# Four fp32 products of zeros on TensorE between the transposes of x and the products with Wx

### What is the reference?

```python
def lstm_forward(x, h0, Wx, Wh, b):          # x (8,512,256), h0 (8,256), Wx, Wh (256,1024)
    xW = jnp.einsum('ntd,dg->ntg', x, Wx) + b
    def step(carry, xw_t):
        prev_h, prev_c = carry
        a = xw_t + prev_h @ Wh
        i, f, o = sigmoid of the first three quarters of a; g = tanh of the last
        next_c = f * prev_c + i * g
        next_h = o * jnp.tanh(next_c)
        return ((next_h, next_c), next_h)
    ...
return x + lstm_forward(x, cond_1024, Wx, Wh, b)
```

### What does the change do?

After the transposes of the first block of x, TensorE waits until VectorE has copied the transposed b and until the tile of zeros is made, and then multiplies the identity by the zeros four times, 128x256 each in fp32, into the bank that held the transposed b. The second block of x is transposed into that same bank later.

```diff
+    def pe_keep_busy(pe):
+
+        pe.wait_ge(bT_copied, 1)
+        pe.wait_ge(zeros_made, 1)
+        for _ in range(4):
+            nc.tensor.matmul(BT_BANK[:, 0:W], ident[:, :], zeros[:, :], start=True, stop=True, skip_group_check=True)
...
             pe_transpose_x(pe, 0)
+            pe_keep_busy(pe)
             for b, c in UNITS:
                 if c == 0:
                     pe.wait_ge(xT_copied, b + 1)
```

### Where does the old version spend its time?

One profiled execution on the slowest core, in us unless ns is written; L12 is line 12 of the kernel. 1 busy time (PEld: TensorE's weight loads), 2 busy tenths in 40 slices (PEclk: granted clock), 3 DMA queues, 4 the chain that ended last, 5 costly groups with the idle time before them and its releaser, 6 DMA issues.

```text
span 130.6 us, 1755 instructions; the slowest of 8 cores (128.8 to 130.6 us)
## 1 busy us (share of the span) xinstructions
PE 86.6 (66%) x559; PEld 61.5 (47%) x560; DVE 102.5 (78%) x262; ACT 87.5 (67%) x192; POOL 4.9 (4%) x24
## 2 busy tenths in 40 slices
PE   6559999976555556888846395554665696796400
PEld 2247868854433334666624253332344465564300
DVE  0700342778999999999999999999999999889920
ACT  4440456969788877777775766757478878886710
POOL 7000320000000000000000000000000000000000
PEclk9999999999999999999999959999599999999975
DMA  3699000000000000000000000000000000000220
GB/s 98 155 230 298 25 0 0 5 0 0 3 0 3 0 0 0 5 0 0 0 0 0 3 5 0 0 0 0 0 0 0 0 0 0 5 5 0 80 80 5
DMA packets 3804, 3.28 MB, mean 25 GB/s; under 512 B 457, under 2 KB 3537, under 8 KB 3794
## 3 DMA queue, kind: packets, MB, share of 16 engines
q1 hardware_dynamic: 3778, 3.15, 8.4%
q10 hardware_dynamic: 16, 0.00, 0.0%
HBM read 2.63 MB, written 0.52 MB: 24 GB/s over the span
## 4 chain that ended last, share of the span: by engine, by line
DVE 57%; PE 16%; issue 11%; ACT 6%; DMA 5%; SPq 1%; DVEq 0%
DVE cell L407 25%; PE Z L743 13%; DVE S L451 8%; DVE product L395 5%; DVE H L420 5%; DMA wx<-Wx 5%; DVE H L417 4%; DVE H L413 3%; ACT tanh_cell L353 3%; ACT gates L343 1%; DVE delta L429 1%; DVE product L391 1%; PE Z L254 1%; DVE delta L434 1%; ACT tanh L353 1%
## 5 line engine op out<-in xcount | busy, mean ns | idle before, releaser
L254 PE MATMUL Z<-delta,wh_round 128*128 128x256 f16 (+1 forms) x320 | 45.1, 285 | 22.5 <-DVE delta L434 14.2
L254 PEld LDWEIGHTS Z<-delta,wh_round 128*128 128x128 f16 x320 | 29.7, 101 | 36.0 <-DVE delta L434 19.1
L343 ACT ACTIVATE gates<-Z 128x768 f16<-128x768 f32 (+1 forms) x40 | 32.1, 803 | 2.7 <-PE Z L743 2.7
L353 ACT ACTIVATE tanh_cell<-cell 128x256 f32<-128x256 f32 x28 | 11.7, 417 | 16.0 <-DVE cell L407 16.0
L337 ACT ACTIVATE gates<-Z 128x256 f32<-128x256 f32 (+1 forms) x52 | 19.1, 366 | 0.2 <-PE Z L743 0.2
L743 PE MATMUL Z<-xT,wx 128*128 128x256 f32 x64 | 17.1, 431 | 3.0 <-DMA wx<-Wx 3.0
L395 DVE TENSOR_TENSOR product<-gates 128x256 f16<-128x256 f16 (+1 forms) x40 | 13.5, 338 | 6.4 <-ACT gates L343 5.3
L743 PEld LDWEIGHTS Z<-xT,wx 128*128 128x128 f32 x64 | 13.8, 220 | 6.0 <-issue 3.8
L353 ACT ACTIVATE tanh<-cell 128x256 f16<-128x256 f32 x24 | 10.0, 416 | 7.5 <-DVE cell L407 7.5
L407 DVE TENSOR_TENSOR_SCAN cell<-gates,cell,product 128x256 f32<-128x256 f16 (+1 forms) x20 | 14.9, 744 | 0.0
L407 DVE TENSOR_TENSOR_SCAN cell<-gates,product 128x256 f32<-128x256 f16 (+1 forms) x20 | 13.7, 684 | 0.0
(11 more groups left out here) (70 smaller groups left out, 91.4 us busy)
## 6 DMA issues: line engine op xcount, KB each, us to landing
wx<-Wx SPq DMA_DIRECT2D x4, 256.0 KB, 5.9
wh<-Wh SPq DMA_DIRECT2D x2, 512.0 KB, 7.1
x_rows<-x SPq DMA_DIRECT2D x2, 256.0 KB, 5.3
out<-y_rows SPq DMA_DIRECT2D x1, 256.0 KB, 2.7
out<-y_rows SPq DMA_DIRECT2D x2, 128.0 KB, 1.8
b_rows<-b ACTq DMA_DIRECT2D x1, 4.0 KB
h0T<-h SPq DMA_DIRECT2D x1, 1.0 KB, 7.6
b_flat<-b SPq DMA_DIRECT2D x1, 4.0 KB
```

Of the source, the lines that this page charges most:

```text
L254: mm = nc.tensor.matmul(z_of(b, target, g), gate_w(w, k, g, target), moved, start=False, stop=True, skip_group_check=True)
L343: nc.scalar.activation(gate_of(tiles, b, c, I, 3), z_of(b, c, I, 3), ACT.Sigmoid, scale=DOWN).then_inc(s.gate_done[b][c], 1)
L353: nc.scalar.activation((tanh_16 if cheap else tanh_cell)[c][:, span(b)], cell[c][:, span(b)], ACT.Tanh, scale=0.5 if by_tanh else 1.0).the ...
```

### How fast was the old version?

| | us |
|---|---|
| Median of three runs | 133.03 (131.92 to 134.91) |
| Profiled execution, own time | 132.42 |
| Its span on the slowest core (0) | 130.6 |
| Spans of all cores | 128.8 to 130.6 |
| PE busy | 86.6 (66%) |
| DVE busy | 102.5 (78%) |
| ACT busy | 87.5 (67%) |

### What did the forecast say?

The prediction took TensorE to bound the front, until 25.95 us, and VectorE the later sweeps. It summed 133.0 minus 1.3 to 2.1 to about 131.4 us, range 130.0 to 133.3.

### Faster or slower?

The edit cost 0.56% of the run time.

The changed kernel took 133.25 us (median of 20 runs, 132.82 to 133.46), the kernel before 132.56 (20 runs, 131.72 to 134.91). The ratio is 1.0056, 95% interval 1.0036 to 1.0076: half a per cent slower.

A forecast was written before the change was run, and what follows sets the result against it.

The forecast's parts named there:

- The front: Kernel front: waits run through Wx's arrival, then TensorE's x·Wx products until 25.95 us, with TensorE the bound.
- The slow pace of the first 16 products: First x·Wx products: 6.32 us against 3.62 for the next 16, looking like TensorE at 1.2 GHz, then 2.4.
- The zeros: Four added 128x256 products, 0.4 us each, fill about 5.1 to 6.8 us inside the wait for Wx, delaying nothing.
- The gain is capped near 2.1 us: Products with Wx: of 2.7 us gained in full, or 1.3 if the clock rises during them, at most 2.1 arrives.
- The reason given for the cap: Last bank: ScalarE's four starts (1.66 us at 19.34) follow its tanh and can move up to about 18.5.
- The failed step: Behind the first 16 products: work moves up, the last 16 starting near 20.2 us instead of 22.3.
- The strongest rival named: Before Wx: idle 1.3 us leaves one core's clock low, 16 products take 6.3 us, time 133.0; no separate chance given.
- The later sweeps: Sweeps after the products with Wx: VectorE's, so they neither add to nor take from the gain.
- The start: Whole kernel before the change: 133.0 us, from which the predicted gain was subtracted.

### Why was the prediction wrong?

The prediction was 131.4 us, from a wait for Wx that TensorE could fill with products of zeros, so that its clock would be up when the real products with Wx begin. The kernel took 133.25 us and became 0.56% slower (interval 0.36 to 0.76%).

The main cause: the warm-up worked, and behind it TensorE's clock was lowered. In the main measurement 79 of 80 pairs of neighbouring cores had a mean granted clock of 0.78 to 0.80 instead of 0.93 to 0.96. In the profiled run it fell from 1.00 to 0.81 on every core at 12.2 to 13.3 us and never came back to 1.00. Run again later beside the kernel before, on one chip, the changed kernel had fallen and untouched cores side by side: over six runs the 24 fallen cores had a mean span of 130.85 us, the 24 untouched ones 128.21, and the kernel before, on that chip, 129.24. So the early clock gives a core 1.0 us (129.24 to 128.21), the fall takes 2.6 us (130.85 to 128.21), and as the slowest of eight cores counts, one fallen pair is enough. There was at least one in each of the changed kernel's 26 runs.

Point by point:

- The front, up to the end of the products with Wx, is TensorE's and sets the end: right. The slowest core's end of these products moved by 0.77 us (25.93 to 26.70) and its span by 1.0 us.
- The slow pace of the first 16 products (6.32 us) is the clock at 1.2 GHz and the zeros cure it: right. They took 3.82 us on the slowest core and 3.62 to 4.15 on the others. The granted clock of the profile read 1.00 at either pace, so only the durations show it.
- The zeros last 1.7 us and delay nothing: wrong. An fp32 product of this kernel is two recorded instructions, so the "16 products" were eight, and four products of zeros last up to 3.62 us, not 1.7. They ended after Wx had come, and the real products began at 8.54 us on the slowest core instead of 8.08 on the slowest before. This costs 0.46 us. It also made the rise before the real products nearly certain: with two products of zeros instead of four, 16 products still took 5.2 to 6.5 us on four of eight cores.
- The gain is capped near 2.1 us and lies between 1.3 and 2.1: without the fall it was somewhat smaller. Untouched cores gained 1.0 us on average. A kernel whose four extra products used real data lost no clock in 4 of 12 runs, and these took 130.41 to 130.89 us against 131.95 before, 1.1 to 1.5 us less. The reason given for the cap was off too. ScalarE's four starts of the last bank were to move from 19.34 to about 18.5 us at best and hold the last products; on an untouched core they came at 17.97, and its products with Wx ended at 23.40 instead of 25.93 us, 2.5 us earlier. The forecast did not miss because of this.
- The failed step: that TensorE would go on at the full pace once its clock was up, so that everything behind the first 16 products moved up unaltered. A lower clock behind them was put at nothing, without a reason. The next 16 took 4.38 us instead of 3.62 and the last 32 took 8.69 instead of 7.17, together 2.3 us lost. With the late start of 0.46 and 0.5 in the gaps between the groups that is 0.8 more than the 2.5 us won.
- The strongest rival named, a clock that stays low through the first products, did not come true. The clock did rise on every core of the profiled run, and the time was not faster for another reason.
- The later sweeps neither add nor take: nearly right, even at 0.81. From the first product of the sweeps to the end it is 104.8 us on the slowest core before and 105.1 after, since VectorE sets the pace there (busy for 31.35 of the 34 us from 26 to 60 us, TensorE for 26.73).
- The start, too, was off: the prediction set out from 133.03, the median of three runs, and 20 runs gave 132.56.

What sets off the fall is settled in part. It needs real data: with the first 16 real products replaced by zeros the clock stayed at 1.00 on all eight cores. It does not need a load at that moment: with Wh held back it fell on a core on which nothing had been loaded for two microseconds. And loads beside full-rate products don't bring it by themselves: with six loads more behind ten microseconds of zeros it fell on 1 of 12 pairs. Whether loads make it likelier stays open. It was not work as such: with zeros until 14.5 us it fell on 0 of 8 pairs.

What went with it was real data at the full rate soon after the start. Take the profiled runs of the kernel before, of the changed kernel (two of it), with Wh loaded later, with extra products of real data and with two products of zeros. In all of them the real products with Wx begin at 7 to 8.7 us. There both cores of a pair ran their first 16 products at full or nearly full rate (3.82 us or less) seven times, and all seven pairs fell; where the slower core took 4.02 us or more, 2 of 17 fell. Where the real products came at 9.2 us or later, after longer zeros, 1 of 16 fell. The lines between these groups were drawn after the runs were seen, and no run set out to test them. As far as they hold, the condition that the change was made to create is the one under which the clock fell.

One reading is that the rise of the clock and the first real data must come together on both cores of a pair, as one large step of load. With eight products of zeros, which set them 1 to 3 us further apart, 12 of 52 pairs fell against 12 of 24 on the same chip. But there the pair that fell in the profiled run was the one whose clock had risen earliest. So this reading is argued and not shown, the share itself is not steady (79 of 80 pairs in the main measurement, 12 of 24 when the changed kernel was run again on one chip), and no run measured the load itself.

In "TensorE: Matmul & The Clock Gate", section "Seeing it yourself", the Trainium skill describes a limiter that takes a die's TensorE clocks to 13/16 once three of its cores run dense products, and is set off by current and not by zeros. The level agrees (0.81), and so does the indifference to zeros. That it takes whole dies does not: fallen pairs were seen alone, with 0.794 on cores 2 and 3 and 0.920 to 0.937 on the other six. Before the run this rule was not among the prediction's rivals. The profile before showed no stretch at 0.81 that would have priced it.

### What carries over to other kernels?

A faster TensorE on all cores at once can cost more than it gives: look at the granted clock of every core after such a change, not only at the group that was meant to get faster, and at the groups behind it. Judge it by the slowest core, since one pair that loses 19% of its clock takes more than the other six cores win. Count how many recorded instructions make one product before costing a filler from a trace: here an fp32 product was two.

### What did the runs show of the hardware that was not expected?

- The granted clock has a level of 0.81 beside full and half. On the 20 fallen cores of the profiled runs it set in 3 to 5 us after the first real products with Wx. On the slowest core it was the highest level from there to the end of the kernel, some 115 us, through sweeps in which TensorE was only some 75% busy.
- It comes by pairs of neighbouring cores. In no run counted here had a core a mean clock of 0.81 or less without its neighbour.
- Zeros themselves brought nothing down: after ten microseconds of them the real products of all 16 profiled cores still ran 16 in 3.62 to 3.72 us. Extra products of real data at the slow pace were followed by the fall less often (9 of 48 pairs) than products of zeros (12 of 24 and 79 of 80), though the first were not run on the same chip as the 12 of 24.
- The sweeps cost nearly the same at 0.81 as at full clock: 105.0 us on the fallen core 0 and 104.5 on the untouched core 5 of the same run.
